# State-space layer of an eight-level network: B and C convolved on TensorE by shifted matmuls, all taps ahead of the loop, decay exponents from constant weights

### What does this kernel compute?

```python
x = _layernorm(x + _L2_ffn_ref(x, ...), axis=-1)          # the level before
x = _layernorm(x + _L3_attn_ref(x, W_in, conv_w, conv_b, dt_bias, A_log, D, norm_w, W_out), axis=-1)

def _L3_attn_ref(u, ...):        # D_INNER 256, D_STATE 64, D_CONV 4, 4 heads of 64, 640 + 4 projected columns
    A = -jnp.exp(A_log)
    zxbcdt = u @ W_in.T
    z, xBC, dt = ...             # 256 columns of z; 256 of x, 64 of B, 64 of C; 4 of dt
    dt = softplus(dt + dt_bias)
    xc = conv_general_dilated(xBC, conv_w, padding=[(3, 0)], feature_group_count=384)   # 4 taps along time
    xBC = _silu(xc + conv_b)
    x, Bm, Cm = ...
    xs = x * dt[..., None]
    # chunked scan of exp(A * dt): within a chunk, y = (C B^T * exp(segsum(A dt))) xs; between chunks, states
    y = Y_diag + Y_off + x * D[:, None]
    y = y * _silu(z)
    y = y * rsqrt(mean(y * y) + 1e-5) * norm_w
    return y @ W_out.T
```

### What was edited?

B and C are no longer projected and then convolved. At load time the four taps of their 128 channels are spread over all partitions (`cwb`, 256 KB by DMA), and GpSimd multiplies the projection's weights by each tap (`wbc`). Each chunk then takes four matmuls over the transposed tokens, each shifted by one token more, added in PSUM; ScalarE takes the SiLU with the bias straight from there. VectorE keeps the taps of the two groups of x, all ahead of the loop, and so do ScalarE's SiLUs. The opening has another order on all engines: the first chunk is projected before the others are transposed, VectorE normalises chunks 2 and 3 of the level before, and two idle matmuls (`keep_clock(2)`) stand ahead. The decay exponents swap operands: the strictly lower mask is the stationary operand, and the steps times the upper mask move, 512 columns in one matmul.

The diff, without the loads and the new semaphores:

```diff
+        cwb = sb("cwb", [P, P, 4])
+        wbc = sb("wbc", [P, 4, P])
...
-        lmat = carve(A, 14400, 2, 2, N_HEADS3, P)
-        xraw = carve(A, 0, 3, NTOK)
+        lmat = carve(A, 14400, 2, N_HEADS3, 2, P)
+        xraw = carve(A, 0, 2, NTOK)
...
-        def xbc_bank(n):
-            return (4, 5, 6, 2, 3)[n % 5]
+        def x_bank(c, k):
+            return (4, 4, 0, 2)[c] + k
+
+        def bc_bank(c):
+            return (6, 4, 5, 0)[c]
 
         def z_bank(n):
-            return (0, 1, 7, 6, 2, 3, 4, 5)[n]
+            return (1, 2, 3, 6, 1, 3, 0, 1)[n]
...
+            pool.wait_ge(s_cw, 16)
+            for j in range(4):
+                g.tensor_tensor(wbc[:, j, :], wT[:, W3IN + 4 * P:W3IN + 5 * P], cwb[:, :, 3 - j],
+                                ALU.mult).then_inc(s_wbc, 1)
...
-                g.tensor_tensor(lmat[:, b % 2], below[:].unsqueeze(1).unsqueeze(1).broadcast_to([P, 2, N_HEADS3, P]),
-                                d_a[:, 2 * b:2 * b + 2, :].unsqueeze(3).broadcast_to([P, 2, N_HEADS3, P]),
+                steps = d_a[:, 2 * b:2 * b + 2, :].rearrange("p i h -> p h i")
+                g.tensor_tensor(lmat[:, b % 2], tri[:].unsqueeze(1).unsqueeze(1).broadcast_to([P, N_HEADS3, 2, P]),
+                                steps.unsqueeze(3).broadcast_to([P, N_HEADS3, 2, P]),
                                 ALU.mult).then_inc(s_lm, 1)
...
-            for c in range(NC):
-                ln_apply(5, c)
-
-            act.wait_ge(s_hd, 80)
-            a.activation(hd[:, 2, :], hd[:, 0, :], ACT.Exp).then_inc(s_ea, 1)
-            for c in range(NC):
-                xT_out(6, c)
-
             def z_out(c):
                 for k in range(2):
                     act.wait_ge(s_z, 2 * c + k + 1)
...
                     a.activation(sz[:, i:i + 2, :], ps[:, z_bank(2 * c + k), :].rearrange("p (t c) -> p t c", t=2),
                                  ACT.Silu).then_inc(s_sz, 1)
 
-            def convolved(c):
-
+            def raw_out(c):
+                for k in range(2):
+                    act.wait_ge(s_xp, 2 * c + k + 1)
+                    a.activation(xraw[:, k, CHUNK * c:CHUNK * (c + 1)], ps[:, x_bank(c, k), :], ACT.Copy).then_inc(s_raw, 1)
+
+            def bc_out(c):
+
+                t = slice(CHUNK * c, CHUNK * (c + 1))
+                act.wait_ge(s_bcp, c + 1)
+                a.activation(xc[0:NSTATE, 2, t], ps[0:NSTATE, bc_bank(c), :], ACT.Silu,
+                             bias=cols[0:NSTATE, 5:6]).then_inc(s_bc, 1)
+                a.activation(cT[0:NSTATE, t], ps[NSTATE:P, bc_bank(c), :], ACT.Silu,
+                             bias=cols[NSTATE:P, 39:40]).then_inc(s_bc, 1)
+
+            def x_silu(c):
                 t = slice(CHUNK * c, CHUNK * (c + 1))
                 for k in range(2):
-                    act.wait_ge(s_conv, 3 * c + k + 1)
+                    act.wait_ge(s_conv, 2 * c + k + 1)
                     a.activation(xc[:, k, t], xc[:, k, t], ACT.Silu).then_inc(s_xc, 1)
-                act.wait_ge(s_conv, 3 * c + 3)
-                a.activation(xc[0:NSTATE, 2, t], xc[0:NSTATE, 2, t], ACT.Silu).then_inc(s_xc, 1)
-                a.activation(cT[0:NSTATE, t], xc[NSTATE:P, 2, t], ACT.Silu).then_inc(s_xc, 1)
-
-            for c in range(NC):
-                t = slice(CHUNK * c, CHUNK * (c + 1))
-                for k in range(3):
-                    n = 3 * c + k
-                    act.wait_ge(s_xbc, n + 1)
-                    a.activation(xraw[:, k, t], ps[:, xbc_bank(n), :], ACT.Copy).then_inc(s_raw, 1)
-                if c == 0:
-
-                    act.wait_ge(s_sp1, 1)
-                    a.activation(d_n, d_n, ACT.Exp).then_inc(s_actc, 1)
-                    act.wait_ge(s_actc, 1)
-                    a.activation(d_l, d_n, ACT.Ln, bias=1.0).then_inc(s_sp2, 1)
-                if c == 1:
-                    act.wait_ge(s_cum, 1)
-                    a.activation(dexp, ps[:, 7, 64:128].rearrange("p (k b h) -> p k b h", k=2, b=BATCH),
-                                 ACT.Exp).then_inc(s_dexp, 1)
-            convolved(0)
-            for c in range(NC):
-                z_out(c)
-            convolved(1)
-            convolved(2)
+
+            ln_apply(5, 0)
+            xT_out(6, 0)
+            ln_apply(5, 1)
+            raw_out(0)
+            xT_out(6, 1)
+            xT_out(6, 2)
+            xT_out(6, 3)
+            raw_out(1)
+            act.wait_ge(s_sp1, 1)
+            a.activation(d_n, d_n, ACT.Exp).then_inc(s_actc, 1)
+            act.wait_ge(s_actc, 1)
+            a.activation(d_l, d_n, ACT.Ln, bias=1.0).then_inc(s_sp2, 1)
+            raw_out(2)
+            raw_out(3)
+            bc_out(0)
+            x_silu(0)
+            bc_out(1)
+            x_silu(1)
+            z_out(0)
+            z_out(1)
+            x_silu(2)
+            bc_out(2)
+            x_silu(3)
+            bc_out(3)
+            z_out(2)
+            z_out(3)
+            act.wait_ge(s_cum, 1)
+            a.activation(dexp, ps[:, 7, 64:128].rearrange("p (k b h) -> p k b h", k=2, b=BATCH),
+                         ACT.Exp).then_inc(s_dexp, 1)
...
-                if p == 8:
-                    convolved(3)
...
-                if layer in BURST:
+                if layer == 5:
+                    dve.wait_ge(s_xtok, normalised(5, 1))
+                    ln_apply(5, 2)
+                    ln_apply(5, 3)
...
-                dve.wait_ge(s_raw, 3 * c + k + 1)
+                dve.wait_ge(s_raw, 2 * c + k + 1)
...
+            taps(1, 0)
             dve.wait_ge(s_ea, 1)
             v.tensor_scalar(hd[:, 2, :], hd[:, 2, :], -1.0, None, ALU.mult)
             dve.wait_ge(s_sp2, 1)
             link(v.scalar_tensor_tensor(out=d_dt, in0=d_v, scalar=0.0, in1=d_l, op0=ALU.max, op1=ALU.add))
             v.tensor_tensor(d_a, d_dt, head4(hd[:, 2, :]), ALU.mult).then_inc(s_a, 1)
-            taps(0, 2)
-            for c in (1, 2):
-                for k in range(3):
+            taps(1, 1)
+            for c in (2, 3):
+                for k in range(2):
                     taps(c, k)
 
             def xs_out(b):
...
                         scores_out(b + 1)
                     if b == 7:
                         ln_apply(6, 1)
-                if p in (0, 2, 4):
-                    taps(3, p // 2)
...
                     mm = te.matmul(ps[:, c, P * i:P * (i + 1)], xqT[:, P * t:P * (t + 1)], bwq, start=True, stop=True)
                 mm.then_inc(s_out, 1)
 
-            for c in range(NC):
-                x_transpose(6, c)
-            for c in range(NC):
-                xcs = xT[:, CHUNK * c:CHUNK * (c + 1)]
+            keep_clock(2)
+
+            def project_x(c):
                 pe.wait_ge(s_xT, 6 * NC + c + 1)
-                for k in range(3):
-                    n = 3 * c + k
-                    if n >= 5:
-                        pe.wait_ge(s_raw, n - 4)
-                    te.matmul(ps[:, xbc_bank(n), :], wT[:, W3IN + P * (2 + k):W3IN + P * (3 + k)], xcs,
-                              start=True, stop=True).then_inc(s_xbc, 1)
+                if c:
+                    pe.wait_ge(s_raw, 2)
+                if c >= 2:
+                    pe.wait_ge(s_xT, 6 * NC + (2, 4)[c - 2])
+                for k in range(2):
+                    te.matmul(ps[:, x_bank(c, k), :], wT[:, W3IN + P * (2 + k):W3IN + P * (3 + k)],
+                              xT[:, CHUNK * c:CHUNK * (c + 1)], start=True, stop=True).then_inc(s_xp, 1)
+
+            def conv_bc(c):
+
                 if c == 0:
-                    for t in range(NT):
-                        pe.wait_ge(s_xT, 6 * NC + t // CT + 1)
-                        mm = te.matmul(ps[:, 7, N_HEADS3 * t:N_HEADS3 * (t + 1)], xTt(t), wT[:, W3IN + 640:W3IN + 644],
-                                       start=True, stop=True)
-                    mm.then_inc(s_dtp, 1)
-                if c == 1:
-
-                    pe.wait_ge(s_a, 1)
-                    apair = d_a.rearrange("p (b two) h -> p b two h", two=2)
-                    te.matmul(ps[:, 7, 64:96], below[:], apair[:, :, 0, :], start=True, stop=True)
-                    te.matmul(ps[:, 7, 96:128], tri[:], apair[:, :, 1, :], start=True, stop=True).then_inc(s_cum, 1)
-            for c in range(NC):
+                    pe.wait_ge(s_wbc, 4)
+                else:
+                    pe.wait_ge(s_raw, 6 if c == 3 else 4)
+                src = xT[:, CHUNK * c:CHUNK * (c + 1)].rearrange("p (b t) -> p b t", b=2)
+                acc = ps[:, bc_bank(c), :].rearrange("p (b t) -> p b t", b=2)
+                for j in range(4):
+                    mm = te.matmul(acc[:, :, j:SEQ], wbc[:, j, :], src[:, :, 0:SEQ - j], start=(j == 0), stop=(j == 3))
+                mm.then_inc(s_bcp, 1)
+
+            def project_dt():
+                for t in range(NT):
+                    pe.wait_ge(s_xT, 6 * NC + t // CT + 1)
+                    mm = te.matmul(ps[:, 7, N_HEADS3 * t:N_HEADS3 * (t + 1)], xTt(t), wT[:, W3IN + 640:W3IN + 644],
```

(79 more changed lines are left out.)

### Where does the old version spend its time?

One profiled execution on the slowest core, in us unless ns is written; L12 is line 12 of the kernel. 1 busy time (PEld: TensorE's weight loads), 2 busy tenths in 40 slices (PEclk: granted clock), 3 DMA queues, 4 the chain that ended last, 5 costly groups with the idle time before them and its releaser, 6 DMA issues.

```text
span 541.3 us, 7464 instructions
## 1 busy us (share of the span) xinstructions
PE 459.0 (85%) x2575; PEld 344.9 (64%) x2575; DVE 330.0 (61%) x872; ACT 222.1 (41%) x442; POOL 205.0 (38%) x272
## 2 busy tenths in 40 slices
PE   4788989899977999999999897792669868998892
PEld 2457559567873776666666796391536746887772
DVE  1787965299437783223333057766848979857584
ACT  1325643784150355333333221027175942363434
POOL 3596795000043791000000026577133025664624
PEclk9999999999968999999999998797667977999898
DMA  7920000200000000212220000000000000000002
GB/s 146 243 48 2 0 2 23 80 1 2 1 0 0 2 0 2 51 52 59 71 75 1 2 1 1 0 2 0 0 0 2 0 0 1 2 0 2 1 2 78
DMA packets 22718, 12.93 MB, mean 24 GB/s; under 512 B 5644, under 2 KB 22424, under 8 KB 22680
## 3 DMA queue, kind: packets, MB, share of 16 engines
q1 hardware_dynamic: 22680, 12.45, 9.0%
HBM read 11.40 MB, written 1.05 MB: 23 GB/s over the span
## 4 chain that ended last, share of the span: by engine, by line
PE 60%; DVE 18%; POOL 9%; ACT 6%; issue 5%; DMA 1%; SPq 1%; POOLq 0%; DVEq 0%; ACTq 0%
PE ps L1755 6%; PE ps L1780 6%; DVE arena_b L1346 5%; PE ps L1783 5%; PE ps L1808 3%; PE ps L1595 3%; PE ps L1637 3%; POOL rstd L552 3%; PE ps L1602 3%; PE ps L1655 2%; PE ps L1645 2%; PE ps L1731 2%; PE ps L1830 2%; PE ps L1487 1%; PE ps L1515 1%
## 5 line engine op out<-in xcount | busy, mean ns | idle before, releaser
L550 POOL TENSOR_SCALAR nmr<-mv 128x4 f32<-128x4 f32 x32 | 7.6, 238 | 210.6 <-DVE mv L1076 209.5
L1248 DVE TENSOR_TENSOR arena_a<-ps,arena_b 128x320 f32<-128x320 f32 (+1 forms) x64 | 31.4, 492 | 65.1 <-PE ps L1783 55.5
L869 ACT ACTIVATE arena_b<-ps 128x320 f32<-128x320 f32 (+1 forms) x64 | 27.7, 435 | 59.9 <-PE ps L1780 59.8
L1780 PE MATMUL ps<-arena_b,arena_a 128*128 128x320 f32 x128 | 45.5, 437 | 1.9 <-DVE arena_a L1248 1.0
L1081 DVE TENSOR_SCALAR x_tok<-x_tok,mv,rstd 128x128 f32<-128x128 f32 x72 | 33.3, 521 | 19.6 <-POOL nmr L553 19.5
L1071 DVE TENSOR_TENSOR x_tok<-ps,x_tok 128x512 f32<-128x512 f32 x20 | 13.6, 679 | 39.4 <-PE ps L1808 20.1
L1755 PE MATMUL ps<-arena_a 128*128 128x320 f32 x128 | 35.9, 433 | 0.6 <-DVE arena_a L1248 0.6
L552 POOL TENSOR_TENSOR rstd<-rstd,mhalf 128x4 f32<-128x4 f32 x32 | 34.6, 1080 | 2.7
L1346 DVE SCALAR_TENSOR_TENSOR arena_b<-arena_a,cols,arena_b 128x510 f32<-128x510 f32 (+2 forms) x36 | 34.7, 965 | 1.3
L621 POOL TENSOR_TENSOR arena_a<-arena_a 128x640 f32<-128x640 f32 x16 | 27.4, 1746 | 18.6 <-DVE arena_a L1221 15.1
L728 ACT ACTIVATE x_tok<-x_tok,nmr,rstd 128x128 f32<-128x128 f32 x56 | 23.2, 482 | 25.9 <-POOL nmr L553 25.9
(11 more groups left out here) (281 smaller groups left out, 1084.3 us busy)
## 6 DMA issues: line engine op xcount, KB each, us to landing
arena_a<-in_L_ffn_w SPq DMA_DIRECT2D x16, 192.0 KB, 2.9
arena_a<-in_L_ffn_w SPq DMA_DIRECT2D x8, 224.0 KB, 2.3
x_tok<-in_L_attn_x SPq DMA_DIRECT2D x4, 256.0 KB, 7.2
out<-x_tok SPq DMA_DIRECT2D x4, 256.0 KB, 2.3
arena_a<-in_L_ffn_w SPq DMA_DIRECT2D x2, 256.0 KB, 6.7
arena_a<-in_L_attn_W_q SPq DMA_DIRECT2D x1, 512.0 KB, 5.2
arena_a<-in_L_attn_W_k SPq DMA_DIRECT2D x1, 512.0 KB, 6.9
arena_a<-in_L_attn_W_v SPq DMA_DIRECT2D x1, 512.0 KB, 6.7
```

Of the source, the lines that this page charges most:

```text
L869: a.activation(esil[dst, n % 2, :], ps[src, 4 + n % 2, 0:HALF_SLOTS], ACT.Silu).then_inc(s_sil, 1)
L1248: v.tensor_tensor(eh[r, e % 2, j, HALF_SLOTS * hb:HALF_SLOTS * (hb + 1)], ps[r, (6 if full else 4) + m % 2, 0:HALF_SLOTS], esil[r, m % 2, ...
L1780: te.matmul(ps[:, 4 + n % 2, 0:HALF_SLOTS], ew13[e % 2][:, P * j:P * (j + 1)], rhs, start=True, stop=True).then_inc(s_eh1, 1)
```

### How long did it take before?

| what | us |
|---|---|
| median of 3 runs | 543.28 |
| the profiled execution's own time | 542.98 |
| span of its trace | 541.3 |
| busy: TensorE (PE) | 459.0 (85%) |
| busy: VectorE (DVE) | 330.0 (61%) |
| busy: ScalarE (ACT) | 222.1 (41%) |
| busy: GpSimd (POOL) | 205.0 (38%) |
| granted TensorE clock, mean | 0.926 |

### What was predicted before the run?

The prediction took VectorE to bound the kernel where the change acts; 4 us at the loop's start, 8 in the loop and 2 from the decay matmuls sum to 14 us, giving 529.5 us, range 523 to 536.

### What happened to the run time?

The edit saved 1.6% of the run time.

The kernel after took 534.24 us, the median of 4 runs (532.88 to 535.91), against 543.1 us for the kernel before beside it (542.82 to 544.46): a ratio of 0.9839, with a 95% interval of 0.9813 to 0.9866. The profiled execution's span fell from 541.3 to 532.3 us.

A forecast was written before the change was run, and what follows sets the result against it.

The forecast's parts named there:

- Faster, 529.5 us, 523 to 536: Whole kernel: predicted time and range; faster by over 0.3% given 0.93, within 0.3% 0.04, slower 0.03.
- Three batches give about 8 us.: In the loop: three tap sets go, each about 5.2 us of VectorE; steps of 9 to 10 us become 6.4.
- A gain of 4 us: Ahead of the loop: the first product of scores and decays comes at 435.5 in place of 439.30.
- the first tap: In the opening: with the new order the first tap starts near 400, about 4 us earlier than 404.18.
- ScalarE's tail behind VectorE's last set: Ahead of the loop: last SiLUs, two chunks of z and a table load, from 429 to the first product at 435.5.
- the last set: In the opening: VectorE's last tap set ends near 429, 7 us earlier.
- VectorE's eight sets: Ahead of the loop: VectorE keeps eight tap sets of about 2.8 us, one fewer than before.
- Some 2 us in all: Decay matmuls: 8 pieces at 0.154 us become two at 0.457, about 0.3 us less per half batch.
- The other side: Opening: added matmuls cost twice as much at the lower clock, loop starts some 15 us later, 546 us; slower given 0.03.

### Why was the prediction right, and where its terms were off?

The main cause is a pair of moves that pay only together: the last chunk's taps leave the loop, which gives 7.9 us there (68.32 to 60.44 us in the traces), and four other tap sets, those of B and C, leave VectorE, which makes room ahead of the loop. Four kernels show it (ratios are to the kernel before, measured beside each):

| | chunk 3's taps and SiLUs in the loop | ahead of the loop |
|---|---|---|
| B and C's taps on VectorE | 543.1 us (before) | 542.38 us, ratio 1.0023 (0.9985 to 1.006) |
| B and C convolved on TensorE | 540.64 us, ratio 0.9954 (0.9924 to 0.9984) | 534.24 us, ratio 0.9839 (0.9813 to 0.9866) (after) |

With the sets moved ahead and B and C kept on VectorE, the loop's first product came 8.4 us later; with the four sets of B and C gone it came 1.0 us later, and the loop's 7.9 us remain. The lower row of the table also has the opening's new order and its two idle matmuls; no run takes these apart from the move of B and C, so what each gives ahead of the loop is not shown.

- **Faster, 529.5 us, 523 to 536.** The direction was right and the range held the 534.24; the forecast fall of 13.6 us was 8.9. The sum was 4 us at the loop's start, 8 in the loop and 2 from the decay matmuls. Only the 8 came, and the loop's 8 alone would give 535, which the range holds.
- **"Three batches give about 8 us."** The prediction took the taps in the loop for steps of 9 to 10 us that would shrink to TensorE's 6.4. They did: the steps from one batch's state read-out to the next, for the second and third batches, went from 9.46 and 10.21 to 6.32 and 6.77, 6.6 us together. With the taps left out of the old loop, and nothing else, they were 6.39 and 6.84. That the sum came out near 8 is in part luck. The first set's batch showed no gain in the profiled trace: from the first product to the first read-out it took 5.21 us before and 5.43 after (4.03 with the old decay matmuls put back, where the loop was granted 1.00). And the SiLUs of chunk 3, which the prediction gave no price, gave 2.5 us in the sixth batch's step (9.28 to 6.76). There VectorE had waited 1.94 us for ScalarE's squares, behind a table load, four SiLUs and a second table load (477.89 to 483.30 us before), and that wait is gone; with the taps left out and the SiLUs kept in the loop it stayed, and the step with it (9.29 us). About 0.7 us returns one batch later.
- **"A gain of 4 us" at the loop's first product.** This is the term that was mis-sized most. Counted from the row that adds the level before to the residual, the loop's first product of scores and decays came 1.0 us later, not 4 us earlier. Of the prediction's steps to it, the first tap came 4.15 us earlier, as forecast, and ScalarE's tail behind VectorE's last set took 6.96 us where the forecast had 6.5 (429 to 435.5). What failed lies between: the last set was to end 7 us earlier and ended 2.5 us earlier. VectorE's eight sets were taken as nearly one block, but it waited 2.74 us for dt's projection, 2.06 us for ScalarE's copy of chunk 1 and 1.87 us for the softplus, 6.7 us in all against 2.4 before. Some 2.8 us of this went with the granted clock of 0.70 over 400 to 410: with the old decay matmuls put back and 1.00 granted there, the same three waits were 3.85 us and the first product came 1.8 us earlier than in the kernel before. With chunk 1 projected ahead of dt the waits were gone and the first product came 3.7 us earlier than in the kernel after, but at 0.83, and only 0.9 us earlier than in the execution granted 1.00. The tail is a limit of its own: with the z of two chunks left out the first product came 2.7 us earlier.
- **"Some 2 us in all" for the decay matmuls.** Off too: with the decay matmuls in their old form the kernel took 534.31 us, and seven steps of the loop differed by 0.3 us. At the full clock a set in eight pieces took 1.16 us and the one matmul of two pieces 1.13 us, where the prediction had 8 x 0.154 = 1.23 and 2 x 0.457 = 0.91. Its 0.154 us was a mean that held stretches at the lower clock, where such a set took 2.04 us in the kernel before.
- **The other side: added matmuls at the lower clock.** It came in small part. Over 400 to 410 us the granted clock was 0.70, which between its two levels of 1.2 and 2.4 GHz means over half the stretch at the lower. The dt projection took 4.65 us, and 3.63 us with the old decay matmuls put back and 1.00 granted. That cost some 2.8 us, not the 15 of this rival, and the kernel before had a clock of 0.67 there as well. In the profiled loop of the kernel after only the first batch, up to the last read-out, ran in part at the lower clock.
- **Chance.** About 1.7 us of the profiled 9.0 arose before 20 us, in unchanged code, where the same matmuls took 1.46 us after and 2.77 us before. That is close to the ratio of the two clock levels, but the granted clock shown over 10 to 20 us is 1.00 in both, so the cause stays open. The layer itself gave 6.9 us in that trace. In the variant with the old decay matmuls, where the layer starts as late as in the kernel before, it gave 10.8: 119.23 to 108.42 us from the residual's row to the last batch's sum. Between the two lies the 8.9 us of the medians.

The three additions of one tap set took 2.32 us alone and 5.38 us beside two GpSimd products of 4.46 us together, in the opening of the kernel after (2.31 and 5.34 us before). The Trainium skill, "SBUF — State Buffer", the section on the two sides of SBUF, says that a VectorE operation with two SBUF inputs and a GpSimd one that reads SBUF exclude each other for a whole instruction. The 3.06 us lost agree with waiting for GpSimd in part or whole of each product.

What stays open is what lets the clock fall at the loop's start in some executions and not in others. In three profiled ones TensorE had been idle for 3.12 us just ahead of it. The kernel after was back at the full clock about 3 us after TensorE began again. The variant with chunk 1 projected ahead of dt stayed at half until about 460 us, over 20 us in which TensorE was busy 10.00 of every 10 us. The variant with the old decay matmuls was granted 1.00 throughout.

### What carries over to other kernels?

Taking work out of a loop wins only if the place it goes to has room: count the sets on the engine that already bounds that place, and move some to an engine with slack in the same change. Price an opening by the waits between engines and by the last engine's tail ahead of the loop, not by the busiest engine's sum: here the first tap came 4 us earlier and the loop's first product did not. Before an order is credited with a shorter opening, compare the granted clock of the two traces. Where the clock of TensorE can fall, time a faster opening over several executions: here a loop with two steps at half clock took 70.07 us in place of 60.44, more than the 3.7 us that its opening had gained.

### What did the runs show of the hardware that was not expected?

- In the variant with chunk 1 of x projected ahead of dt the granted clock stayed at 0.50 over 440 to 460 us with TensorE busy throughout; two loop steps took 11.81 and 10.43 us there, against 6.32 and 6.77 in the kernel after, mostly at the full clock. Executions of that one kernel, of which one was profiled (540.32 us), ranged from 532.74 to 541.83 us.
- At the full clock, the decay sums of half a batch took 1.13 us as 512 columns through one stationary operand, in two pieces, and 1.16 us as four times 128 columns through four, in eight: in this loop changing the weights cost nearly nothing.
- The order of f32 work on ScalarE can hide in another engine's wait: two table loads of 1.28 us and four SiLUs in the middle of the loop showed up as VectorE's 1.94 us wait, one batch later.
